# Batch 0's key maxima among the convolution's matmuls, the last batch's first attention in batch 0's tile loop, and wider gaps between the tile loops' maxima

## The chip, the core and the metric

The kernel runs on one core of a Trainium2 chip. Five engines of the core work side by side, each with its own instruction queue: PE (TensorE, matmuls), DVE (VectorE), ACT (ScalarE), POOL (GpSimd) and SP (SyncE, which here issues DMA transfers). They wait for each other through semaphores. Matmuls write to PSUM, which has eight banks of 512 float32 per partition. The metric is the device time of one execution in microseconds (us).

## What is computed

Four batches of 750 rows with 128 channels go through a tower. Cut to its frame:

```python
h = tok(x)                      # per-position softmax taps applied to x, conv of 31 taps to 512
                                # channels, SELU, product with W2 -> 720 rows of 128 per batch
h = h + attn0(layernorm(h))     # causal attention, 720 rows, inner width 64
h = h + ffn0(layernorm(h))
h = h + attn1(layernorm(h))     # 720 queries against 7200 keys and values of the batch
h = h + moe(layernorm(h))       # 64 experts, top 6, and two shared ones
```

`attn1` is the part that the change is about: scores of 720 queries with 7200 keys, softmax over the keys, weighted sum of the values, a product with `fc_w`, the residual and a layer norm.

## The kernel before

Sizes: `B` = 4 batches, `T` = 720 rows = `R` = 6 blocks of `P` = 120; `KEYS` = 7200 keys = `NCH` = 14 chunks of `CH` = 512 and a tail of 32; a tile of the tile loop is 128 keys, so 56 tiles and the tail.

**The convolution.** For every batch PE runs 48 quarters of (mostly) 12 matmuls of 128x360 (lines L1507 to L1509 in `conv`). Four quarters are one product; there are three products p = 0, 1, 2 for each of four channel groups. When a product ends, DVE combines it (`product_done`, L1074 to L1084) and for p = 1 and p = 2 runs a chain of SELU steps with ACT in its middle (`selu`, L1061 to L1065). After each quarter stand side steps, placed by `side_steps(b)`: the next batch's taps (`mix`: logits, band transpose L1423, apply L1426), the last batch's `down` (product with W2, L1437) and that batch's first attention (`attn`, L1458 to L1485, with the statistics, L1102 and L1111, on DVE). Each engine goes through the same list in the same order. All of logits, band, apply and `down` write to one PSUM bank, number 3; `shared_turns` gives each use a number and lets PE wait until the last user's reader (DVE or ACT) is done with the bank. The statistics' square root is done by POOL (`power_of_variance`, L665 to L668), and ACT's `norm` (L806) waits for it.

**Between convolution and tile loops** (an interlude): PE runs `down` of batch 3, then the maxima of batch 0, which are 84 matmuls 120x512 of all queries with all keys (`maximum_of`, L1607, banks 7, 6 and 4 in turn) with a DVE maximum over the 512 keys behind each (L1186), and between them the first attention of batch 3 (`LAST_ATTN_STEPS`). Meanwhile SP loads the keys and values of batch 0, POOL splits each chunk into a high and a low float16 part (`split`, L706 to L709), and SP transposes the values by DMA. The maxima are the softmax shifts (`shifts`), so the first tile waits for all of them.

**The tile loops.** There is one for each batch. For a tile, PE makes the scores of 128 keys with 720 queries (`key_scores`: L1628/1629 high, L1632 with the low key part, L1637 the shift), ACT takes the exponential (L873 to float16, L874 in float32), DVE subtracts for the low part (`low_part`, L1179), and PE weighs the values (`weigh`: L1654/1655 with the high part, L1658 with the low part, which waits for L1179). PE runs `key_scores(t+1)` before `weigh(t)`. Beside the tiles of batch b, PE and DVE make the 84 maxima of batch b + 1 in bank 4 (three for two tiles), and each loop has `beside` steps on all engines: in loop 0 `END` (batch 3's remaining layers: x L1549 and query L1552 on PE), in loops 1 to 3 `POST` (the previous batch's fc, norm and router). PE meets the waits in program order, so an instruction behind a waiting one waits too.

After the four loops the MoE products follow; the change does not touch them.

Of the kernel before, what the change touches and what calls it, by code (L numbers as in the profile page):

```python
# [73 lines left out]
DOWN, ATTN, MIX = "down", "attn", "mix"  # L74
# [6 lines left out]
LAST_ATTN_STEPS = ATTN_STEPS[1:-6]  # L81
# [41 lines left out]
def shared_turns():  # L123
# [50 lines left out]
END_STEPS = [("dve", "sum", 0, 1), ("dve", "sum", 1, 2), ("dve", "stats", 0, 3), ("dve", "stats", 1, 4),  # L174
             ("dve", "stats", 2, 5), ("act", "norm", 0, 7), ("act", "norm", 1, 8), ("dve", "add", 0, 9),
             ("dve", "add", 1, 10), ("dve", "stats", 3, 11), ("dve", "stats", 4, 12), ("dve", "stats", 5, 13),
             ("act", "norm", 2, 15), ("act", "norm", 3, 16), ("pe", "x", 0, 17), ("act", "x", 0, 18),
             ("pe", "x", 1, 19), ("act", "x", 1, 20), ("pe", "query", 0, 21), ("act", "query", 0, 22),
             ("dve", "query", 0, 23), ("pe", "query", 1, 24), ("act", "query", 1, 25), ("dve", "query", 1, 26)]
END, POST = "end", "post"  # L180
# [13 lines left out]
def beside(b, engine=None, tile=None, pair=None):  # L194


    steps = [(0, e, t, None, (END, B - 1, what, k)) for e, what, k, t in END_STEPS]
    for n in range(B):
        last = n + 1 == B
        steps += [(n + 1, e, None if last else t, i if last else None, (POST, n, what, k))  # L200
                  for e, what, k, t, i in POST_STEPS]
    return [x for n, e, t, i, x in steps if (b is None or n == b) and e == engine
            and (tile is None or t == tile) and (pair is None or i == pair)]
# [6 lines left out]
def uses(b, tile):  # L210

    return len([0 for n in range(b) for _ in beside(n, "pe")]) + len(
        [0 for n in range(tile) for _ in beside(b, "pe", n)])
# [46 lines left out]
def tower(nc, d, out):  # L260
    ctx = ExitStack()
    with ctx:
# [36 lines left out]
        zero6 = sb("zero6", [P, R])  # L299
        eps = sb("eps", [P, R])  # L300
# [21 lines left out]
        for n in range(2):  # L322
# [72 lines left out]
        kf = [region_c.take(CH) for _ in range(2)]  # L395
        vf = [region_c.take(CH) for _ in range(2)]
# [21 lines left out]
        assert region_c.at <= keys_at  # L418
        region_c.at = 0
# [20 lines left out]
            post_full post_free klo_ready v_split mx_ps mx_free shift_ready  # L440
# [44 lines left out]
        def attn_banks(b):  # L485

            return 4 if b + 1 < B else 0
# [29 lines left out]
        def _(sp):  # L517
# [28 lines left out]
            def turn(b, c, u):  # L546

                at = slice(4 * c, 4 * c + 4) if isinstance(c, int) else bass.ds(c * 4, 4)
                sp.wait_ge(s["v_split"], CHUNKS * b + 2 + c)
                sp.dma_start_transpose(v_hi[b % 2][:, at, 0:C], vt[u][:, 0]).then_inc(s_vt[u], 16)  # L550
                sp.dma_start_transpose(v_lo[b % 2][:, at, :], vt[u][:, 1]).then_inc(s_vt[u], 16)

            def load(b, c, u, at):

                sp.wait_ge(s["klo_ready"], 2 + CHUNKS * b + c)
                sp.dma_start(kf[u], d["k"][b, :, at]).then_inc(s_kf[u], 16)
                if b or not isinstance(c, int) or c > 1:
                    sp.wait_ge(s["v_split"], CHUNKS * b + c)
                sp.dma_start(vf[u], d["v"][b, :, at]).then_inc(s_vf[u], 16)

            for b in range(B):

                if b >= 1:
                    sp.wait_ge(s["klo_ready"], 2 + CHUNKS * (b - 1) + 1)
                    sp.wait_ge(s["v_split"], CHUNKS * (b - 1) + 1)
                sp.dma_start(kf_tail, d["k"][b, :, KT * KW:]).then_inc(s_tail, 16)
                sp.dma_start(vf_tail, d["v"][b, :, KT * KW:]).then_inc(s_tail, 16)
                for c in range(2):
                    load(b, c, c, slice(c * CH, (c + 1) * CH))

                if b == 0:

                    sp.wait_ge(s["prod_full"], 3 * MC * B)
                if b == 1:

                    sp.wait_ge(s["shared_full"], len(SHARED))
                sp.wait_ge(s["v_split"], CHUNKS * b + 1)
                sp.dma_start_transpose(v_hi[b % 2][:, KT:KT + 1, 0:C], vt_tail[:, 0]).then_inc(s_vt_tail, 16)
                sp.dma_start_transpose(v_lo[b % 2][:, KT:KT + 1, :], vt_tail[:, 1]).then_inc(s_vt_tail, 16)
                with sp.Fori(1, NCH // 2) as c2:  # L580
                    for u in range(2):
                        load(b, 2 * c2 + u, u, bass.ds(sp.snap(c2 * (2 * CH) + u * CH), CH))
                        turn(b, 2 * c2 + u - 2, u)
                for c in range(NCH - 2, NCH):
                    turn(b, c, c % 2)
# [39 lines left out]
        def _(pool):  # L625
# [47 lines left out]
            for n in range(3 * (B - 1)):  # L673
                power_of_variance(n + 1)
# [3 lines left out]
            for b in range(B):  # L678
                kh, kl = k_hi[b % 2], k_lo[b % 2]
                if b == 1:  # L680

                    pool.wait_ge(s["shared_full"], len(SHARED))
                    ones_columns(b)
# [14 lines left out]
                def split(c2, u):  # L698
                    at = bass.ds(c2 * (2 * CH) + u * CH, CH)
                    pool.wait_ge(s_kf[u], 16 * ((NCH // 2) * b + c2 + 1))  # L700
                    pool.wait_ge(s_vf[u], 16 * ((NCH // 2) * b + c2 + 1))
                    if b or not isinstance(c2, int) or c2:

                        pool.wait_ge(s_vt[u], 32 * ((NCH // 2) * b + c2))
                    pool.wait_ge(s["ones_ready"], 1)
                    own.link(g.tensor_copy(kh[:, at], kf[u]))  # L706
                    g.tensor_tensor(kl[:, at], kf[u], kh[:, at], ALU.subtract).then_inc(s["klo_ready"], 1)
                    own.link(g.tensor_copy(vt[u][:, 0], vf[u]))
                    g.tensor_tensor(vt[u][:, 1], vf[u], vt[u][:, 0], ALU.subtract).then_inc(s["v_split"], 1)  # L709

                if b == 0:

                    for c in range(NCH):
                        split(c // 2, c % 2)
                        if c == 1:
                            power_of_variance(3 * (B - 1) + 1)

                            pool.wait_ge(s["prod_full"], 3 * MC * B)
                            ones_columns(0)
                else:  # L720
                    done = 3 * (B - 1) + 1 if b == 1 else 3 * B + 2 * (b - 2)
                    tiles = [t for e, what, k, t, *_ in (END_STEPS if b == 1 else POST_STEPS)
                             if (e, what) == ("dve", "stats") and k % 3 == 2]
                    for c in range(NCH):
                        split(c // 2, c % 2)
                        for n, t in enumerate(tiles):
                            if t // 4 == c:

                                power_of_variance(done + n + 1)
# [25 lines left out]
        def _(act):  # L755
# [120 lines left out]
            def step(kind, b, what, k):  # L876
                (end if kind == END else post)(b, what, k)
# [44 lines left out]

            for what, k in LAST_ATTN_STEPS:
                attn(B - 1, what, k)
# [60 lines left out]
        def _(dve):  # L985
# [172 lines left out]

            for what, k in MIX_ALONE:
                mix(0, what, k)  # L1160
            dve.wait_ge(s["const_in"], CONST_IN)
            for b in range(B):
                for m, p, quarter, steps in layer_order(b):
                    if quarter == 3:
                        product_done(b, m, p)
                    for kind, at, what, k in steps:
# [4 lines left out]
                        if kind == DOWN:  # L1171
                            down(at, k)
            for k in range(2):
# [8 lines left out]
            def maximum_of(b, c, r):  # L1182
                dve.wait_ge(s["mx_ps"], MAXIMA * b + 1 + R * c + r + 1)

                bk = (7, 6, 4)[r % 3] if b == 0 else 4
                v.tensor_reduce(mxk[:, r, bass.ds(c + 1, 1)], bank(bk, P), AX, ALU.max).then_inc(s["mx_free"], 1)  # L1186

            def prepare(b, c, part):

                for r in ((0, 1), (2,), (3, 4), (5,))[part]:  # L1190
                    maximum_of(b, c, r)

            def prepare_tail(b):
                dve.wait_ge(s["mx_ps"], MAXIMA * b + 1)
# [3 lines left out]
            def shifts(b):  # L1198

                dve.wait_ge(s["mx_free"], 1 + MAXIMA * (b + 1))  # L1200
                own.link(v.tensor_reduce(nm[:], mxk, AX, ALU.max, negate=True))
                for r in range(R):
# [667 lines left out]
```

## Time and profile before

| | us |
|---|---|
| three runs | 1646.83, 1650.11, 1660.38 (median 1650.11) |
| the profiled execution | 1647.7 |
| its span on the core | 1645.9 |

| engine | busy us | share of the span |
|---|---|---|
| PE | 1529.1 | 93% |
| DVE | 1052.4 | 64% |
| ACT | 721.6 | 44% |
| POOL | 559.5 | 34% |

A busy PE is a PE with a matmul in its pipeline; a matmul's end overlaps the next one's start, so the distance from start to start is what an added matmul costs. The stretches of the span, read from the first instruction of each stage: the convolution of batch 2 runs from 283.6 to 406.9 us and of batch 3 to 517.8, the interlude to 605.3, tile loop 0 to 757.1, loop 1 to 930.8, loop 2 to 1104.1, loop 3 to 1244.4, and then the MoE products to the end.

### The profile page before, as it was taken

The page shows a single profiled execution, that of the slowest core. Times are in us where ns is not written, and L with a number is a line of the kernel's source. Part 1 is how long each engine was busy: PE and PEld are TensorE (multiplying, and loading weights), DVE is VectorE, ACT ScalarE, POOL GpSimd, SP SyncE. Part 2 cuts the span into 40 slices and gives each one's busy share as a digit, 9 for nine tenths or more (in the row PEclk, how much of TensorE's full clock was granted, in tenths as well). Part 3 has the DMA queues.
Part 4 walks back from the last instruction along what each step waited for, and adds up shares of the span by engine and source line. Part 5 has one row for each costly group of instructions (what it writes and reads, how often), then busy time and mean ns, then how long its engine had stood idle before and what let it go on. Part 6 is the DMA issues. An engine that isn't in the chain of part 4 may idle for free. (4 is left out here: it accounts for less than half of the span.)

```text
span 1645.9 us, 30649 instructions
## 1 busy us (share of the span) xinstructions
PE 1529.1 (93%) x11598; PEld 1018.1 (62%) x11598; DVE 1052.4 (64%) x2087; ACT 721.6 (44%) x1269; POOL 559.5 (34%) x603
## 2 busy tenths in 40 slices
PE   2889998998997789999998999899999999999998
PEld 2556765765665447777777777678885444444444
DVE  4755545545234887776867777765565876877766
ACT  2231222222122126555554555456665665465554
POOL 2110001001004834602370235100795654555555
PEclk9999999999999879999999999999999999999999
DMA  8320100100001733602240223100122443344443
GB/s 218 89 89 23 29 26 17 29 26 21 1 1 53 184 88 78 143 1 73 59 123 21 65 72 94 37 23 2 54 85 88 131 130 92 123 136 132 138 130 107
DMA packets 142651, 124.74 MB, mean 76 GB/s; under 512 B 86613, under 2 KB 123949, under 8 KB 141485
## 3 DMA queue, kind: packets, MB, share of 16 engines
q1 hardware_dynamic: 127053, 110.62, 24.8%
q0 software_dynamic: 1152, 8.39, 1.6%
q10 hardware_dynamic: 14304, 3.81, 1.2%
q8 instruction: 92, 1.51, 0.4%
q14 instruction: 50, 0.41, 0.1%
HBM read 102.54 MB, written 5.28 MB: 66 GB/s over the span
## 5 line engine op out<-in xcount | busy, mean ns | idle before, releaser
L1186 DVE TENSOR_REDUCE region_c<-ps 120x1 f32<-120x512 f32 x336 | 225.6, 688 | 110.3 <-PE ps L1607 107.0
L873 ACT ACTIVATE region_c<-ps 128x720 f16<-128x720 f32 (+1 forms) x228 | 175.3, 769 | 274.5 <-PE ps L1637 274.5
L745 POOL TENSOR_TENSOR region_k<-region_c,region_k 128x480 f16<-128x480 f32 x198 | 217.1, 1100 | 174.0 <-ACT region_k L960 173.9
L1179 DVE TENSOR_TENSOR region_c<-ps,region_c 128x720 f16<-128x720 f32 (+1 forms) x228 | 206.1, 904 | 90.4 <-ACT ps L874 86.5
L1507 PE MATMUL ps<-region_k 128*128 128x360 f16 (+1 forms) x752 | 240.6, 320 | 5.2 <-ACT m L852 5.2
L1509 PE MATMUL ps<-region_k 128*128 128x360 f16 (+1 forms) x752 | 240.0, 319 | 0.0
L1508 PE MATMUL ps<-region_k 128*128 128x360 f16 (+1 forms) x752 | 239.7, 319 | 0.0
L665 POOL TENSOR_TENSOR vare<-mv,eps 120x6 f32<-120x6 f32 x20 | 4.0, 198 | 631.3 <-DVE mv L1111 631.3
L1654 PE MATMUL ps<-region_k,region_c 128*120 128x129 f16 (+1 forms) x1368 | 179.9, 221 | 0.0
L1655 PE MATMUL ps<-region_k,region_c 128*120 128x128 f16 (+1 forms) x1368 | 179.2, 220 | 0.0
L874 ACT ACTIVATE ps<-ps 128x720 f32<-128x720 f32 (+1 forms) x228 | 174.5, 766 | 0.0
L1655 PEld LDWEIGHTS ps<-region_k,region_c 128*120 128x120 f16 (+1 forms) x1368 | 159.8, 134 | 15.6 <-issue 0.6
L1654 PEld LDWEIGHTS ps<-region_k,region_c 128*120 128x120 f16 (+1 forms) x1368 | 164.2, 134 | 7.1 <-issue 0.3
L1356 DVE SCALAR_TENSOR_TENSOR ps<-ps,gates 128x480 f32<-128x480 f32 x192 | 127.9, 666 | 56.6 <-PE ps L1734 34.3
L960 ACT ACTIVATE region_k<-region_c 128x480 f16<-128x480 f32 x198 | 118.8, 600 | 79.9 <-DVE region_c L1362 79.4
L1607 PE MATMUL ps<-region_k,region_b 128*120 128x512 f16 x336 | 134.4, 411 | 19.0 <-DVE region_c L1186 12.3
L1732 PE MATMUL ps<-region_b,region_k 128*128 128x480 f16 x396 | 147.0, 371 | 3.7 <-DVEq L1364 2.2
L1733 PE MATMUL ps<-region_b,region_k 128*128 128x480 f16 x396 | 146.8, 371 | 0.0
L1734 PE MATMUL ps<-region_b,region_k 128*128 128x480 f16 x396 | 146.7, 370 | 0.0
L1628 PE MATMUL ps<-region_b,region_k 128*128 128x360 f16 (+1 forms) x456 | 142.9, 319 | 1.1 <-DVE region_c L1186 1.1
L1629 PE MATMUL ps<-region_b,region_k 128*128 128x360 f16 (+1 forms) x456 | 142.8, 319 | 0.0
L954 ACT ACTIVATE region_k<-ps 128x480 f32<-128x480 f32 x198 | 111.7, 564 | 70.6 <-PE ps L1734 70.3
(232 smaller groups left out, 2730.6 us busy)
## 6 DMA issues: line engine op xcount, KB each, us to landing
gates<-gates_dram SPq DMA_DIRECT2D x384, 120.0 KB, 2.8
region_c<-in_k SPq DMA_DIRECT2D x56, 256.0 KB, 2.7
region_c<-in_v SPq DMA_DIRECT2D x56, 256.0 KB, 2.9
region_c<-in_WcT POOLq DMA_DIRECT2D x8, 1024.0 KB, 6.4
region_c<-in_experts SPq DMA_DIRECT2D x18, 352.0 KB, 2.9
gates<-band_dram SPq DMA_DIRECT2D x26, 189.0 KB
region_k<-region_c SPq DMA_TRANSPOSE x120, 2.8
region_c<-in_xw SPq DMA_DIRECT2D x26, 63.0 KB
```

Of the source, the lines that this page charges most:

```text
L745: g.tensor_tensor(a_lo[u], ac[u], a_hi[u], ALU.subtract).then_inc(s["a_lo_ready"], 1)
L873: a.activation(halves(p_hi[u][0:parts]), st, ACT.Exp).then_inc(s["p_hi_ready"], 1)
L874: a.activation(st, st, ACT.Exp).then_inc(s["exp_sum"], 1)
L1179: v.tensor_tensor(halves(p_lo[u][0:parts]), two(2 * u, parts), halves(p_hi[u][0:parts]), ALU.subtract).then_inc(s["lo_ready"], 1)
L1186: v.tensor_reduce(mxk[:, r, bass.ds(c + 1, 1)], bank(bk, P), AX, ALU.max).then_inc(s["mx_free"], 1)
L1507: mm(o, wh[:, m, j], xh[:, j:j + w], start=(j == 0), stop=False)
L1508: mm(o, wh[:, m, j], xl[:, j:j + w], start=False, stop=False)
L1509: last = mm(o, wl[:, m, j], xh[:, j:j + w], start=False, stop=(j == n - 1))
L1654: mm(sums(r), ph, vh, start=False, stop=False, skip_group_check=True)
L1655: mm(sums(r, C), ph, vl, start=False, stop=False, skip_group_check=True)
L1732: mm(o, wh[:, bass.ds(sq * 128, 128)], xh, start=True, stop=False)
L1733: mm(o, wh[:, bass.ds(sq * 128, 128)], xl, start=False, stop=False)
```

## The change

It has three parts.

1. Batch 0's 84 maxima and the one over the tail leave the interlude. They become side steps of the convolution, one in each quarter from quarter 6 of batch 2 to quarter 42 of batch 3, and use the shared bank 3. For them POOL copies one key chunk at a time to float16 (`stage_keys`: `k16`, one buffer, new `CAST` instructions 128x512 and DMA issues on POOL's queue), in program order with `power_of_variance`.
2. The first attention of batch 3 leaves the interlude too. It becomes `SOLO` steps in batch 0's tile loop (tiles 0 to 44) on bank 5. Half of `END` moves from loop 0 to loop 1. Keys and values of batches 0 and 1 are loaded and split in turn (`ITEMS`), and batch 0's tiles wait for their own chunk only. `down` of batch 3 stands behind the first `key_scores`.
3. In the tile loops the first and second maximum of an even tile, which were around `weigh`, now stand inside `key_scores(t+1)` and inside `weigh(t)`; on DVE the second comes behind the `beside` steps and no longer ahead of them (`prepare_second`).

```diff
+def max_steps(b):
+    if b not in (B - 2, B - 1):
+        return []
+    if b == B - 2:
+        return [(6 + n, n) for n in range(R * NCH // 2)]
+    return [(n - R * NCH // 2, n) for n in range(R * NCH // 2, R * NCH + 1)]
 def side_steps(b):
+    steps += [(at, (MAX, 0, "max", n)) for at, n in max_steps(b)]
+    if b == B - 1:
+        steps.append((steps[-1][0] + 2, (MAX, 0, "shift", 0)))
 def shared_turns():
-            if what not in ("logits", "band", "apply", "h"):
+            if what not in ("logits", "band", "apply", "h", "max"):
...
+            def stage_keys(c):
+                if c:
+                    pool.wait_ge(s["shared_full"], SHARED[MAX, 0, "max", R * c - 1][0])
+                g.tensor_copy(k16[:, 0:n], src).then_inc(s["k16_ready"], 1)
+                pool.wait_ge(s["k16_ready"], c + 1)
+                if c + 1 < NCH:
+                    pool.dma_start(kf[0], d["k"][0, :, (c + 1) * CH:(c + 2) * CH]).then_inc(s["k16_in"], 16)
+            for b in range(1, B):
+                work = [(at + 0.25, "power", 3 * (b - 1) + x[3] + 1) for at, x in side_steps(b) if x[2] == "stats"]
+                work += [(at - 0.5, "keys", n // R) for at, n in max_steps(b) if n % R == 0]
+                for _, what, n in sorted(work):
...
+            def first_maximum(n):
+                pe.wait_ge(s["k16_ready"], n // R + 1)
+                _, bk, left, _ = SHARED[MAX, 0, "max", n]
+                pe.wait_ge(s[left[0]], left[1])
+                    last = mm(bank(bk, P), q_hi[:, 0, n % R * P:(n % R + 1) * P], k16, start=True, stop=True)
+                last.then_inc(s["shared_full"], 1)
...
-            prepare_tail(0)
-            for k in range(2):
-                down(B - 1, k)
-            for c in range(NCH):
-                for u in range(2):
-                    for r in range(3 * u, 3 * u + 3):
-                        maximum_of(0, c // 2, c % 2, r)
-                    for what, k in LAST_ATTN_STEPS[2 * c + u:2 * c + u + 1]:
-                        attn(B - 1, what, k)
...
                 key_scores(b, 0, 0)
                 zero_sums(True)
+                if b == 0:
+                    for k in range(2):
+                        down(B - 1, k)
+                    pe.wait_ge(s["prod_free"], 3 * MC * B)
+                    pe.wait_ge(s["dve_read"], SHARED[DOWN, B - 1, "h", 1][3])
...
-                            key_scores(b, 8 * i + t + 1, (t + 1) % 2)
-                        if b + 1 < B:
-                            maximum_of(b + 1, i, u, (0, 2, 3, 5)[t % 4])
-                        weigh(b, 8 * i + t, t % 2)
-                            if t % 2 == 0:
-                                maximum_of(b + 1, i, u, (1, None, 4)[t % 4])
+                            key_scores(b, 8 * i + t + 1, (t + 1) % 2, row=early)
+                        if third and t % 2:
+                            maximum_of(b + 1, *third)
+                        weigh(b, 8 * i + t, t % 2, row=second if t % 2 == 0 else None)
```

The instruction order shows the places. First PE in the convolution of batch 2, at the end of quarter 13, before the change: the last conv matmul (L1509), a band transpose (L1423, bank 3), a score of the attention (L1472), the next quarter.

```order
L1509 MATMUL ps<-region_k 128x361
L1423 MATMUL ps<-ident,gates 126x96 [waits dve_read,band_in0]
L1423 MATMUL ps<-ident,gates 126x96 x3
L1472 MATMUL ps<-region_c 120x120 [waits t_free,s_free]
L1507 MATMUL ps<-region_k 128x361
```

The same place after it, with the lines of the changed file (conv L1687 to L1689, maximum L1662, band L1588, score L1637):

```order
L1689 MATMUL ps<-region_k 128x361
L1662 MATMUL ps<-region_c,region_b 120x512 [waits dve_read,k16_ready]
L1588 MATMUL ps<-ident,gates 126x96 [waits dve_read,band_in0]
L1588 MATMUL ps<-ident,gates 126x96 x3
L1637 MATMUL ps<-region_c 120x120 [waits t_free,s_free]
L1687 MATMUL ps<-region_k 128x361
```

A maximum now stands at the end of the quarter, directly ahead of the band transpose, and both wait for bank 3 through `dve_read`.

Second, POOL's queue around quarter 35 of batch 2, before: one reciprocal root of the variance (L665 to L668) follows the other.

```order
L668 TENSOR_TENSOR nbias<-zero,nbias 120x6 [waits pool_own]
L665 TENSOR_TENSOR vare<-mv,eps 120x6 [waits norm_done,var_ready]
L666 TENSOR_TENSOR rstd<-vare,power 120x6 [waits pool_own]
L667 TENSOR_TENSOR nbias<-mv,rstd 120x6 [waits pool_own]
L668 TENSOR_TENSOR nbias<-zero,nbias 120x6 [waits pool_own]
```

After: the four steps of a root (L725 to L728) stand between the issue of a key chunk's DMA (L746) and the copy of that chunk to float16 (L743).

```order
L746 DMA region_c<-in_k 128x512 [waits k16_ready]
L725 TENSOR_TENSOR vare<-mv,eps 120x6 [waits norm_done,var_ready]
L726 TENSOR_TENSOR rstd<-vare,power 120x6 [waits pool_own]
L727 TENSOR_TENSOR nbias<-mv,rstd 120x6 [waits pool_own]
L728 TENSOR_TENSOR nbias<-zero,nbias 120x6 [waits pool_own]
L743 CAST region_c<-region_c 128x512 [waits shared_full,k16_in]
L746 DMA region_c<-in_k 128x512 [waits k16_ready]
```

The copy is behind the root in the queue, and the root waits for `var_ready`, which DVE's statistics set.

Third, PE in a tile loop, at an even tile, before: the maximum (L1607) stands behind the shift matmuls (L1637) of `key_scores` and ahead of `weigh` (L1654), and the second behind the low part of `weigh` (L1658).

```order
L1629 MATMUL ps<-region_b,region_k 128x360
L1632 MATMUL ps<-region_b,region_k 128x360 x2
L1637 MATMUL ps<-region_c,ones 128x360 x2
L1607 MATMUL ps<-region_k,region_b 120x512 [waits mx_free,klo_ready]
L1654 MATMUL ps<-region_k,region_c 120x129 [waits p_hi_ready]
```

That was the first maximum; the second, a little later in the same tile, before:

```order
L1655 MATMUL ps<-region_k,region_c 120x128
L1658 MATMUL ps<-region_k,region_c 120x129 [waits lo_ready]
L1658 MATMUL ps<-region_k,region_c 120x129 x5
L1607 MATMUL ps<-region_k,region_b 120x512 [waits mx_free,klo_ready]
L1628 MATMUL ps<-region_b,region_k 128x360 [waits lo_ready]
```

It stood behind all of `weigh`, next to the following `key_scores`.

After: the first maximum (L1820) stands between the high and low parts of `key_scores` (L1845, L1850), and the second between the high and the low part of `weigh` (L1882, L1887).

```order
L1845 MATMUL ps<-region_b,region_k 128x360
L1820 MATMUL ps<-region_k,region_b 120x512 [waits mx_free,klo_ready]
L1850 MATMUL ps<-region_b,region_k 128x360 x2
L1855 MATMUL ps<-region_c,ones 128x360 x2
L1881 MATMUL ps<-region_k,region_c 120x129 [waits p_hi_ready]
```

It has moved ahead of the four matmuls of the low part and the shift. The second maximum after the change:

```order
L1882 MATMUL ps<-region_k,region_c 120x128
L1820 MATMUL ps<-region_k,region_b 120x512 [waits mx_free,klo_ready]
L1887 MATMUL ps<-region_k,region_c 120x129 [waits lo_ready]
L1887 MATMUL ps<-region_k,region_c 120x129 x5
L1844 MATMUL ps<-region_b,region_k 128x360 [waits lo_ready]
```

The second has moved ahead of the six low-part matmuls, and no longer stands behind the wait for `lo_ready`.

## Rows read from the trace of the kernel before

**Rows 1.** Windows by stage: stretch, length, busy PE, PEld, DVE, ACT, POOL, PEclk, DMA.
```profile
283.60:406.90 123.30, 118.09 (x791) 81.62 (x790) 61.83 (x185) 28.39 (x70) 6.20 (x12) 1.00 0.10 25
406.90:517.80 110.90, 108.44 (x727) 74.27 (x725) 41.70 (x133) 22.39 (x57) 14.21 (x25) 1.00 0.02 6
517.80:605.30 87.50, 64.74 (x260) 35.56 (x259) 69.04 (x153) 14.08 (x38) 51.92 (x67) 0.82 0.61 147
605.30:757.10 151.80, 150.76 (x1571) 117.39 (x1571) 112.17 (x177) 86.76 (x129) 45.30 (x56) 0.99 0.29 60
757.10:930.80 173.70, 163.21 (x1661) 126.48 (x1659) 126.04 (x233) 90.99 (x138) 53.66 (x68) 0.99 0.27 67
```

**Rows 2.** Timeline, end of the convolution: start, duration, instruction, [idle before <-releaser].
```profile
517.78 0.32 PE L1509 MATMUL ps<-region_k 128*128 128x360 f16 x1
...
520.45 0.53 DVE L1065 SCALAR_TENSOR_TENSOR region_k<-region_c 128x360 f32<-128x360 f32 x1
...
521.03 2.88 PE L1437 MATMUL ps<-w_sb,region_k 128*120 128x128 f32 x24 [2.33 <-DVE region_k L1065]
...
524.79 2.85 PE L1437 MATMUL ps<-w_sb,region_k 128*120 128x128 f32 x24 [0.87 <-DVEq L1095]
```

**Rows 3.** Timeline, one maximum in loop 0: PE, the next matmul, DVE's reduction.
```profile
684.06 0.38 PE L1607 MATMUL ps<-region_k,region_b 128*120 128x512 f16 x1
...
684.28 0.22 PE L1654 MATMUL ps<-region_k,region_c 128*120 128x129 f16 x1
...
684.48 0.69 DVE L1186 TENSOR_REDUCE region_c<-ps 120x1 f32<-120x512 f32 x1 [0.67 <-PE ps L1607]
```

**Rows 4.** Timeline, a product end (p = 1) in batch 3's convolution, with POOL's copy.
```profile
507.62 0.32 PE L1507 MATMUL ps<-region_k 128*128 128x360 f16 x1
...
510.45 0.54 DVE L1065 SCALAR_TENSOR_TENSOR region_k<-region_c 128x360 f32<-128x360 f32 x1
510.46 0.99 POOL L706 CAST region_k<-region_c 128x512 f16<-128x512 f32 x1
...
514.43 0.61 POOL L706 CAST region_k<-region_c 128x512 f16<-128x512 f32 x1
```

**Rows 5.** Timeline, batch 2's convolution around its second statistics.
```profile
374.25 1.50 PE L1485 MATMUL ps<-region_c 120*120 120x128 f32 x12
375.58 0.32 PE L1507 MATMUL ps<-region_k 128*128 128x360 f16 x1
...
379.26 0.81 PE L1426 MATMUL ps<-gates,region_c 126*128 126x384 f32 x2
...
384.66 0.52 PE L1423 MATMUL ps<-ident,gates 96*126 96x96 f32 x4 [2.74 <-DVEq L1023]
...
385.02 0.32 PE L1507 MATMUL ps<-region_k 128*128 128x361 f16 x1
...
385.15 0.20 POOL L668 TENSOR_TENSOR nbias<-zero,nbias 120x6 f32<-120x6 f32 x1
...
388.71 0.81 PE L1426 MATMUL ps<-gates,region_c 126*128 126x384 f32 x2
...
396.14 0.39 POOL L668 TENSOR_TENSOR nbias<-zero,nbias 120x6 f32<-120x6 f32 x1
```

**Rows 6.** Timeline: the one long idle of the convolution with half clock behind it.
```profile
87.71 0.58 PE L1423 MATMUL ps<-ident,gates 96*126 96x96 f32 x2 [4.21 <-DMA region_c<-in_xw]
```

**Rows 7.** Windows behind two idle stretches, columns as in rows 1.
```profile
86.10:93.00 6.90, 5.29 (x20) 3.02 (x21) 1.03 (x1) 3.22 (x4) 2.93 (x2) 0.51 0.66 217
594.70:608.40 13.70, 12.53 (x38) 5.27 (x39) 9.32 (x21) 1.97 (x3) 2.12 (x3) 0.50 0.41 93
```

**Rows 8.** Lines of PE, batch 3's convolution: busy, mean ns | idle before.
```profile
L1485 PE MATMUL ps<-region_c 120*120 120x128 f32 x42 | 5.6, 273 | 0.0
...
L1472 PE MATMUL ps<-region_c 128*120 128x360 f32 (+2 forms) x12 | 4.0, 417 | 0.0
```

**Rows 9.** Waits, loops 1 and 2: engine line <- what for: us, times, longest.
```profile
PEld ps L1658 <- DVE region_c L1179: 16.4, 32, 1.5
...
PE ps L1658 <- DVE region_c L1179: 11.0, 17, 1.3
```

More of the change, by code:

```diff
@@ new lines @@
+SOLO_STEPS = ([("dve", "stats", 0, 0), ("dve", "stats", 1, 1), ("dve", "stats", 2, 1), ("act", "norm", 0, 4),
+               ("act", "norm", 1, 5)]
+              + [x for n, what in enumerate(("x", "query", "value")) for k in range(2)
+                 for x in (("pe", what, k, 5 + 2 * n + k), ("act", what, k, 6 + 2 * n + k))])
+for row, at in ((0, 11), (1, 16), (2, 21), (3, 26)):
+    SOLO_STEPS += [("pe", "score", row, at), ("dve", "score", row, at + 1), ("act", "score", row, at + 2),
+                   ("pe", "turn", row, at + 2), ("act", "turn", row, at + 3), ("pe", "weigh", row, at + 3),
+                   ("dve", "weigh", row, at + 4)]
@@ L183, in sum_bank @@
+for row, at in ((4, 31), (5, 38)):
+    SOLO_STEPS += [("pe", "early", row, at), ("act", "early", row, at + 1), ("pe", "score", row, at + 1),
+                   ("dve", "score", row, at + 2), ("act", "score", row, at + 3), ("pe", "front", row, at + 3),
+                   ("act", "front", row, at + 4), ("pe", "turn", row, at + 4), ("act", "turn", row, at + 5),
+                   ("pe", "weigh", row, at + 5), ("dve", "weigh", row, at + 6)]
+SOLO, END, POST = "solo", "end", "post"
 def sum_bank(c):
@@ L194, in beside @@
 def beside(b, engine=None, tile=None, pair=None):
-    steps = [(0, e, t, None, (END, B - 1, what, k)) for e, what, k, t in END_STEPS]
+    steps = [(0, e, t, None, (SOLO, B - 1, what, k)) for e, what, k, t in SOLO_STEPS]
+    steps += [(n, e, t, None, (END, B - 1, what, k)) for e, what, k, n, t in END_STEPS]
     for n in range(B):
@@ L418, in tower @@
         assert region_c.at <= keys_at
+        region_c.at = 3 * T
+        xn_l = region_c.take(R, C)[0:P]
+        v0_l = region_c.take(R, C)[0:P]
+        pr_l = region_c.take(T)[0:P]
+        assert region_c.at <= router_end
+        prT_l = xn_l.rearrange("p r c -> p (r c)")[:, 0:T]
+        yT_l, qg_l = (gates32[:, n * T:(n + 1) * T] for n in range(2))
         region_c.at = 0
@@ L588, in _ @@
+            for n in range(len(turns) - 2, len(turns)):
+                turn_of(n)
             sp.wait_ge(s["klo_ready"], 2 + CHUNKS * B)
@@ L711, in _, with split @@
-                if b == 0:
-                    for c in range(NCH):
[L714 to L729, printed above, removed]
+            def split(b, c):
+                kh, kl = k_hi[b % 2], k_lo[b % 2]
+                n = TURN[b, c]
+                u, at = n % 2, slice(c * CH, (c + 1) * CH)
+                pool.wait_ge(s_kf[u], 16 * (n // 2 + 1))
+                pool.wait_ge(s_vf[u], 16 * (n // 2 + 1))
+                if n >= 2:
+                    pool.wait_ge(s_vt[u], 32 * (n // 2))
+                pool.wait_ge(s["ones_ready"], 1)
+                own.link(g.tensor_copy(kh[:, at], kf[u]))
+                g.tensor_tensor(kl[:, at], kf[u], kh[:, at], ALU.subtract).then_inc(s["klo_ready"], 1)
+                own.link(g.tensor_copy(vt[u][:, 0], vf[u]))
+                g.tensor_tensor(vt[u][:, 1], vf[u], vt[u][:, 0], ALU.subtract).then_inc(s["v_split"], 1)
@@ L1702, in eight @@
                     for t in range(8):
+                        u = t // 4
+                        first, second, third = (((i, u, 3 * (t // 2 % 2) + k) if b + 1 < B else None) for k in range(3))
+                        early = first if t % 2 == 0 else None
                         if last and t == 7:
```

364 lines of the change are left out of this document (257 added, 107 removed).

## The prediction, as it went on record

> **What bounds the kernel now.** I read the windows by stage first, then the timelines at the joints, then the waits of the tile loops. In the windows the reader sees that PE is busy in nearly all of the convolution (118.1 of 123.3 us and 108.4 of 110.9) at full clock, and in 64.7 of only 87.5 us in the interlude, where the granted clock is 0.82 [rows 1]. So two stages are bound by PE, and the interlude is bound by what PE waits for: DVE is busy for 69.0 us there, since each maximum needs a reduction. The tile loops are bound by PE too, with 10.5 us of idle PE in loop 1 (173.7 less 163.2) and 1.0 in loop 0. The change takes away a badly filled stage and puts its matmuls where PE is already full; what counts is whether they bring waits with them.
>
> **A. The interlude goes: -76.** From the last conv matmul to the first `down` pass 3.25 us (517.78 to 521.03), the SELU chain. The two `down` take from 521.03 to 527.64, with 0.87 us between them in which PE waits for DVE to empty bank 3 [rows 2]. Those 9.9 us stay. With 0.9 for the second round trip and 0.4 for the tail's maxima that makes 11.2 us; the first `key_scores` lies under the SELU chain. 87.5 - 11.2 = 76.3.
>
> **B. The maxima's matmuls: +19.** A maximum takes 0.22 us from its start to the next matmul's [rows 3]. 84 x 0.22 + 0.6 for the tail = 19.1.
>
> **C. Waits that they bring into the convolution: +60.** All three come from one fact: the maxima share bank 3 and DVE's queue with the convolution's own steps, and PE cannot pass a waiting matmul.
>
> *C1, the bank.* From a maximum's start to the end of its reduction pass 1.11 us (684.06 to 685.17) [rows 3], and I add 0.2 for the way back, out of the 0.31 us by which 0.87 exceeds the 0.56 us addition that it waits for [rows 2]. PE itself spends 0.22 of these 1.3 us; 1.1 are idle. The order shows a maximum directly ahead of a band, an apply or a `down` at 18 places (eight bands and eight applies in batch 2, two `down` in batch 3): 18 x 1.1 = 20.
>
> *C2, product ends.* At a product with SELU, DVE's chain ends 3.4 us after the product (507.62 to 510.99) [rows 4], or 3.05 (from 517.93) [rows 2]. The reduction is queued behind it: 3.4 + 0.7 + 0.2 = 4.3 us until bank 3 is free, and the next maximum would start after 12 x 0.153 + 0.22 = 2.06 (the 24 matmuls from 375.58 to 379.26 give 0.153 for one [rows 5]). That is a wait of at most 2.2, less where an attention step of up to 1.3 us stands between (374.25 to 375.58) [rows 5]. There are 14 such ends; at 1.1 on the mean 15 us; bounds 0 and 31.
>
> *C3, keys behind the roots.* At quarter 36 the chunk's copy is queued on POOL behind the root of the second statistics. In batch 2 the quarter ends at 379.26, where the apply stands; the root ends at 385.35 [rows 5]. POOL's same copy takes 0.99 us beside a DVE step and 0.61 without one [rows 4]; I take 0.75, since DVE is free at that moment more often than not, and 0.1 to hand over: 386.2, a wait of 6.9 us. With one reduction ahead of the statistics on DVE, 7.5. At quarter 42 the same sum reads: quarter 39 ends at 388.71, quarter 42 at 395.0 (0.8 for the apply, three times 1.84), the third root at 396.53, the copy at 397.4, so 2.3, with the reduction 2.9 [rows 5]. Quarter 6 has a shorter chain, without the addition: 2 to 4, say 3. Both batches: 2 x 13.4 = 27.
>
> 20 + 15 + 27 = 62, less 2 for the idle of 2.74 us ahead of a band in batch 2 [rows 5], which the wait at quarter 36 covers. Bounds: 20, if only the two waits of 7.5 and a few of the others show, and 80, if every product end costs its 2.2.
>
> **D. The clock behind long waits: +7.** After an idle stretch of 4.21 us [rows 6] the granted clock was 0.51 for 6.9 us [rows 7]: the lower level, 1.2 of 2.4 GHz, at a cost of half that, 3.4 us. After the 2.74 us idle the next conv matmul took 0.32 us as always [rows 5]. So the two waits of 7.5 us cost 3.4 each, the others nothing. Bounds 0 and 15 (four of them).
>
> **E. Batch 3's attention in loop 0: +14.2, and -1.5.** Twelve passes of 128 columns take 1.33 us (374.25 to 375.58), 0.11 each [rows 5]; busy time reads 273 ns since ends overlap by 0.16, and a pass of 360 columns takes 417 - 162 = 0.255 [rows 8]. The attention has 42 such passes in `weigh` [rows 8], 21 transposes for it, 12 for the values and 6 for x: 81 x 0.11 = 9.0; 12 score passes and 4 query passes of 360: 4.1; 6 shorter ones: 1.1. They were in the interlude and part of A; loop 0 is full [rows 1], so here they cost in full. The 1.9 us of `END` move from loop 0 to loop 1 and cancel. Loop 0 started at half clock (0.50 up to 608.4) [rows 7]; the 3 us of it past 605.3 cost 1.5, and that goes.
>
> **F. Maxima further apart: -15.** In loops 1 and 2 PE's low part of `weigh` waits for DVE's subtraction 17 times with PE idle, 11.0 us, and its weight load 32 times more, 16.4 us, of which a running matmul covers some [rows 9]. The subtraction is late since DVE does two reductions ahead of the next steps. With one there, and the second matmul ahead of the low part, I give back 7.5 per loop, some 70% of the 10.5 idle in loop 1 [rows 1]; waits for POOL's split of keys stay as they are. Bounds 0, and -25 if nearly all of 11.0 + 16.4 goes.
>
> **Sum.** -76.3 + 19.1 + 60 + 7 + 14.2 - 1.5 - 15 = +7.5 on the profiled execution's 1647.7, 1655. That execution lies 2.4 us below the median of the runs, 1650.1, so 1657 on the median's footing.
>
> **The rivals.**
>
> *The waits are hidden.* If DVE and POOL run ahead more than I read, C is 20 and D nothing: 1657 - 47 = 1610. For it: DVE is busy in only half of batch 2's convolution and POOL in a twentieth [rows 1]. Against it: the waits are of latency and order, not of load.
>
> *The clock never settles.* This is the one on the slower side. If gaps of 1.1 us, one in about every second quarter, are enough to drop the clock, the convolution of two batches, 118 + 108 + 19 = 245 us of PE work, runs at the 0.82 that the interlude shows with its many small gaps [rows 1]: 245 x (1/0.82 - 1) = 54, instead of 7, so 1704. It decides (1667 and more) once the clock costs 17 us in place of 7, that is, once 7% of those 245 us of work run at 1.2 GHz. Against it: the clock stayed up behind the 2.74 us idle of term D [rows 5]. The Trainium skill, in "TensorE: Matmul & The Clock Gate", section "A second HAM failure mode: psum-queue depth-cycling", tells that short idles between groups of matmuls, while PSUM banks are cycled, can make the clock swing between its two levels. By that rule the price of this rival would hold throughout; the interlude's 0.82 agrees with it, the convolution's 1.00 has no such groups to show it.
>
> *The tile loops gain nothing.* The second reduction now stands behind the `beside` steps, and the next maximum waits for it, so F is 0: 1672. For it: PE meets the single bank 4 three times in two tiles either way.
>
> *Loop 0 starves.* POOL now splits two batches' chunks there: 45.3 + 51.9 us busy, with its DMA waits some 118 us [rows 1]. Less than the loop's 151.8, so I hold it off; were the first chunks late, some 20 us, 1677.
>
> **How the numbers follow.** My forecast, with its own bounds, has 0.48, the hidden waits 0.15, the clock 0.11, the tile loops 0.18, starvation 0.08. The range of 1628 to 1688 takes in the third and fourth rival and over half of the way to the first; it leaves out most of the first and of the clock's, about 0.2. One per cent, 16.5 us, is about what a measurement here can tell from no change: faster by more is below 1633.6 (the hidden waits and an edge of mine, 0.17), slower above 1666.6 (the clock, most of the tile loops' and starvation's, and my upper edge, 0.33), between them 0.50.
>
> **What would show it.** In the profile after: an interlude of about 11 us; the convolution of batches 2 and 3 at about 165 and 140 us; waits of the new maximum for POOL's copy of about 7 us at two places with half clock behind them; waits of band and apply of 1.1 us; loop 0 longer by some 12 us at full clock; loops 1 and 2 shorter by 5 to 10 us. The prediction is wrong if the convolution of the two batches grows by under 50 or over 110 us, or if loops 1 and 2 stay.

## The result, and the profile after

The changed kernel takes 1660.8 us in the median of 20 runs (1655.0 to 1665.3), the kernel before 1649.4 in as many: a ratio of 1.0065, with a 95% interval of 1.0051 to 1.0079. That is 11.4 us or 0.7% slower, against 1657 forecast. The profiled execution of the changed kernel took 1665.3 us (span 1663.4), 4.5 above its median; some 3 us of that is half clock in the convolution of batch 1 (last section), where the change adds nothing. The terms below are read from this execution and from the one of the kernel before, whose spans differ by 17.5 us.

The stages, in windows cut at the same events as [rows 1]: convolution of batches 2 and 3, interlude, loops 0 and 1 (columns as there; the granted clock follows the busy times).

```profile
288.60:468.80 180.20, 140.70 (x833) 89.99 (x831) 90.37 (x226) 28.84 (x70) 13.86 (x26) 0.93 0.10 25
468.80:616.90 148.10, 125.25 (x774) 81.64 (x772) 76.40 (x183) 22.40 (x57) 22.14 (x40) 0.95 0.11 29
616.90:630.60 13.70, 9.55 (x67) 8.10 (x66) 5.13 (x8) 1.82 (x3) 8.36 (x13) 0.88 0.21 52
630.60:794.80 164.20, 161.97 (x1661) 127.69 (x1661) 120.98 (x216) 96.11 (x156) 86.94 (x104) 1.00 0.58 124
794.80:961.20 166.40, 163.56 (x1671) 127.04 (x1670) 127.04 (x246) 95.10 (x148) 55.79 (x72) 0.98 0.33 69
```

The interlude is down from 87.5 to 13.7 us. The convolution of the two batches has grown by 56.9 and 37.2 us, and PE, busy for 96 and 98% of these stages before, is busy for 78 and 85%. Loop 0 has grown by 12.4, loop 1 has shrunk by 7.3, and loop 2 (961.2 to 1121.6) by 13. Everything behind loop 2 is as long as before, 541.8 us. Loop 2's window:

```profile
961.20:1121.60 160.40, 158.26 (x1660) 124.37 (x1659) 124.08 (x233) 90.91 (x138) 53.87 (x68) 1.00 0.28 65
```

What PE waits for in the convolution of the two batches (columns: engine, line <- what for: total us, times, longest; L1662 is the maximum, L1665 the tail's, L1588 the band, L1591 the apply, L1602 `down`; L1305 is DVE's signal behind a maximum's reduction, L743 POOL's copy of the keys), batch 2 first, then batch 3:

```profile
PE ps L1662 <- DVEq L1305: 7.5, 5, 3.1
PE ps L1588 <- DVEq L1305: 11.6, 8, 3.4
PE ps L1591 <- DVEq L1305: 8.8, 8, 1.4
PE ps L1662 <- POOL region_c L743: 9.8, 2, 7.2
PE ps L1662 <- issue: 1.8, 1, 1.8
```

```profile
PE ps L1662 <- POOL region_c L743: 10.9, 2, 7.2
PE ps L1662 <- DVEq L1305: 6.0, 6, 1.7
PE ps L1602 <- DVEq L1305: 2.3, 2, 1.4
PE ps L1665 <- POOL region_c L743: 2.3, 1, 2.3
```

The wait for "issue" is the first maximum's, at quarter 6. The 18 places of C1 are there one by one (8 + 8 + 2), with 22.7 us. Where no wait follows a maximum, the next matmul starts 0.22 us behind it, as in [rows 3]:

```profile
311.97 0.38 PE L1662 MATMUL ps<-region_c,region_b 128*120 128x512 f16 x1
312.19 0.32 PE L1687 MATMUL ps<-region_k 128*128 128x360 f16 x1
```

One wait of C3, at quarter 36 of batch 2 (timeline; compare [rows 5], where the same statistics run without a maximum behind them):

```profile
424.08 0.96 DVE L1273 TENSOR_TENSOR h<-h,rows 120x768 f32<-120x768 f32 x1
...
426.97 0.20 POOL L725 TENSOR_TENSOR vare<-mv,eps 120x6 f32<-120x6 f32 x1 [31.27 <-DVE mv L1238]
427.24 1.35 POOL L726 TENSOR_TENSOR rstd<-vare,power 120x6 f32<-120x6 f32 x1
...
429.09 0.61 POOL L743 CAST region_c<-region_c 128x512 f16<-128x512 f32 x1
429.75 0.68 PE L1662 MATMUL ps<-region_c,region_b 128*120 128x512 f16 x1 [7.18 <-POOL region_c L743]
```

POOL waits for the statistics, the key copy waits behind the root in POOL's queue, and PE stands idle for 7.18 us, though the DMA of the chunk that it wants, issued at 395.17, had landed at 398.55.

### The profile page after: what moved, and what is told of

Its sections match the earlier page's. It is cut to its first block and busy times, and to the rows that moved or that the text cites. A ratio compares the mean times of both kernels' runs of the same rounds, so it can differ in the third digit from the quotient of the medians.

```text
span 1663.4 us, 30407 instructions
## 1 busy us (share of the span) xinstructions
PE 1523.9 (92%) x11596; PEld 1016.9 (61%) x11596; DVE 1058.1 (64%) x2085; ACT 723.3 (43%) x1272; POOL 575.9 (35%) x632
## 5 line engine op out<-in xcount | busy, mean ns | idle before, releaser
L1687 PE MATMUL ps<-region_k 128*128 128x360 f16 (+1 forms) x752 | 246.8, 328 | 5.2 <-ACT m L944 5.2
L1688 PE MATMUL ps<-region_k 128*128 128x360 f16 (+1 forms) x752 | 245.9, 327 | 0.0
L1689 PE MATMUL ps<-region_k 128*128 128x360 f16 (+1 forms) x752 | 245.9, 327 | 0.0
L1336 DVE TENSOR_REDUCE region_c<-ps 120x1 f32<-120x512 f32 x252 | 173.5, 688 | 84.1 <-PE ps L1820 81.9
L725 POOL TENSOR_TENSOR vare<-mv,eps 120x6 f32<-120x6 f32 x20 | 3.9, 197 | 526.2 <-DVE mv L1238 526.2
L1882 PE MATMUL ps<-region_k,region_c 128*120 128x128 f16 (+1 forms) x1368 | 179.0, 220 | 0.0
L1882 PEld LDWEIGHTS ps<-region_k,region_c 128*120 128x120 f16 (+1 forms) x1368 | 159.9, 134 | 10.2 <-issue 0.2
L1845 PE MATMUL ps<-region_b,region_k 128*128 128x360 f16 (+1 forms) x456 | 142.5, 318 | 0.0
L1527 DVE TENSOR_TENSOR region_c<-region_k,ps 128x480 f32<-128x480 f32 x192 | 125.6, 654 | 25.9 <-ACT region_k L1081 8.8
```

The source lines that it names most:

```text
L1687: mm(o, wh[:, m, j], xh[:, j:j + w], start=(j == 0), stop=False)
L1688: mm(o, wh[:, m, j], xl[:, j:j + w], start=False, stop=False)
L1689: last = mm(o, wl[:, m, j], xh[:, j:j + w], start=False, stop=(j == n - 1))
L1882: mm(sums(r, C), ph, vl, start=False, stop=False, skip_group_check=True)
```

## The experiments

All times are medians of 4 to 10 runs, and ratios are to runs of the kernel before on the same chip (medians of 1647.1 to 1648.3 us). The changed kernel's 1660.8 was measured beside 1649.4, so differences from it are good to 1 or 2 us. No experiment does part 1 without part 2.

### Part 3 alone

The kernel before with the new order of the loops' maxima on PE and DVE, and nothing else:

```diff
-                            key_scores(b, 8 * i + t + 1, (t + 1) % 2)
+                            key_scores(b, 8 * i + t + 1, (t + 1) % 2, row=early)
...
-                        weigh(b, 8 * i + t, t % 2)
+                        weigh(b, 8 * i + t, t % 2, row=second if t % 2 == 0 else None)
```

> The kernel before with part 3 of the change alone (first maximum inside key_scores, second inside weigh, second reduction behind the beside steps); the interlude stays. Theory (step F): in the changed kernel loops 1 and 2 are 8.1 and 13.0 us shorter, the first of them with 1.9 us of END added; if the order of the maxima does that, this kernel takes 1649 - 21 = 1628, with the waits of weigh's low part for DVE's subtraction nearly gone. Rival: the loops got shorter because keys and values are split further ahead in the changed kernel; then this one stays at 1649, within 5, and the waits behind the subtraction stay.

Measured: 1624.6 us, ratio 0.985 (0.983 to 0.987), 23.7 below the kernel before. The loops, in windows:

```profile
605.50:755.10 149.60, 149.35 (x1572) 117.31 (x1571) 111.92 (x179) 86.66 (x129) 45.31 (x56) 0.99 0.30 61
755.10:917.30 162.20, 159.99 (x1659) 125.49 (x1659) 125.47 (x234) 90.82 (x138) 53.64 (x68) 0.99 0.31 71
917.30:1081.00 163.70, 161.47 (x1659) 126.22 (x1659) 125.91 (x233) 90.82 (x138) 53.69 (x68) 0.98 0.30 67
```

Loops 0 to 2 are 2.2, 11.5 and 9.6 us shorter. The 11.0 and 16.4 us of [rows 9] have become (L1668 is the low part of `weigh` in this file):

```profile
PEld ps L1668 <- DVE region_c L1179: 0.8, 2, 0.4
...
PE ps L1668 <- DVE region_c L1179: 0.5, 2, 0.2
```

So the order alone does it, and the changed kernel is this one plus parts 1 and 2, which cost 1660.8 - 1624.6 = 36 us. (The expectation's 8.1 us for loop 1 is 7.3 in the windows above.)

### Which of the three moves

Part 3 moves the first maximum, the second, and DVE's second reduction. Each of the next three takes one back; no run makes one of them alone.

```diff
-                            key_scores(b, 8 * i + t + 1, (t + 1) % 2, row=early)
-                        if third and t % 2:
-                            maximum_of(b + 1, *third)
+                            key_scores(b, 8 * i + t + 1, (t + 1) % 2)
+                        if third:
+                            maximum_of(b + 1, *(third if t % 2 else first))
```

> The kernel of e1_tiles_only with the first maximum back behind key_scores, so that of part 3 the second maximum inside weigh and DVE's order are left. Theory (the second maximum, behind the wait for the low part, was late by the length of that wait, and the third reduction after it pushed DVE's subtraction back): most of the 23.7 us gain stays, 1630 or less. Rival: the first maximum's earlier place frees DVE before the subtraction: under half of the gain stays, 1637 or more.

Measured: 1650.6, ratio 1.0019 (1.0009 to 1.0029): nothing is left of the gain. The expectation was wrong, and the rival has the time but not the cause: the subtraction is no longer waited for (0.5 us in loops 1 and 2). Instead the two maxima on bank 4 now have only the high part of `weigh` between them, and PE waits for the first one's reduction 57 times in loops 1 and 2 and 25 times, 5.0 us, in loop 0 (L1613 is the maximum in this file):

```profile
PE ps L1613 <- DVE region_c L1186: 11.9, 57, 0.5
...
PEld ps L1613 <- issue: 21.7, 67, 0.8
```

These rows are of loops 1 and 2, which take 171.3 us each, 2 less than in the kernel before; loop 0 takes some 8 us more than there.

Next, DVE's old order with PE's new one:

```diff
+                for r in ((0, 1), (2,), (3, 4), (5,))[part]:
+                    maximum_of(b, c, r)
```

> The kernel of e1_tiles_only with DVE's old order, both reductions ahead of the beside steps; PE as in e1_tiles_only. Theory: the gain is PE's order, so it stays within 4 us: 1625 to 1629. Rival: the beside steps behind two reductions make fc and the router late (2.6 us behind the fc addition in loops 1 and 2 of the kernel before) and take 6 us or more back: 1631 and above.

Measured: 1642.0, ratio 0.996 (0.995 to 0.998): 17 of the 23.7 us are lost, the rival. DVE in loop 1, with the second reduction (864.73) ahead of the router's steps (L1270 to L1272):

```profile
863.43 0.68 DVE L1186 TENSOR_REDUCE region_c<-ps 120x1 f32<-120x512 f32 x1
864.73 0.69 DVE L1186 TENSOR_REDUCE region_c<-ps 120x1 f32<-120x512 f32 x1 [0.62 <-PE ps L1607]
865.34 0.54 DVE L1270 TENSOR_REDUCE den<-region_c 120x6 f32<-120x384 f32 x1
865.91 0.19 DVE L1271 RECIPROCAL rden<-den 120x6 f32<-120x6 f32 x1
866.14 0.56 DVE L1272 TENSOR_TENSOR region_c<-region_c,rden 120x384 f32<-120x384 f32 x1
866.73 0.91 DVE L1179 TENSOR_TENSOR region_c<-ps,region_c 128x720 f16<-128x720 f32 x1
```

DVE idles 0.62 us for the second maximum, with the router's steps queued behind it, and then they stand ahead of the subtraction (866.73). In the new order they fill that idle time, and the second reduction follows them without a wait, as in the kernel with part 3 alone:

```profile
856.98 0.68 DVE L1186 TENSOR_REDUCE region_c<-ps 120x1 f32<-120x512 f32 x1
857.58 0.55 DVE L1274 TENSOR_REDUCE den<-region_c 120x6 f32<-120x384 f32 x1
...
858.98 0.69 DVE L1186 TENSOR_REDUCE region_c<-ps 120x1 f32<-120x512 f32 x1
```

Last, the second maximum back behind `weigh`:

```diff
-                        weigh(b, 8 * i + t, t % 2, row=second if t % 2 == 0 else None)
+                        weigh(b, 8 * i + t, t % 2)
+                        if second and t % 2 == 0:
+                            maximum_of(b + 1, *second)
```

> The kernel of e1_tiles_only with the second maximum back behind weigh; the first stays inside key_scores, and the second reduction behind the beside steps. Theory (what counts is the distance of two maxima on the one bank 4, and that no reduction stands ahead of a late subtraction): the first and second are now 13 matmuls or more apart, but the second and third get nearer, some 1.2 us, and the second reduction falls next to the following subtraction, as in the kernel before: about half of the 23.7 us gain goes, 1636. Rival: the first maximum's place alone makes the gain: 1628 or less.

Measured: 1628.0, ratio 0.987 (0.983 to 0.990), four runs from 1621.8 to 1634.5. The rival, with DVE's order beside it: the first maximum's place and DVE's order make 19 of the 23.7 us in the medians, and the second's place cannot be told from nothing here. Loops 1 and 2 take 163.0 and 162.2 us, against 162.2 and 163.7 with part 3 alone. The slowest of these runs, the profiled one, has two stretches of half clock in the convolution, which this edit doesn't touch (last section).

### Parts 1 and 2: two key buffers

```diff
-                if c:
-                    pool.wait_ge(s["shared_full"], SHARED[MAX, 0, "max", R * c - 1][0])
+                if c > 1:
+                    pool.wait_ge(s["shared_full"], SHARED[MAX, 0, "max", R * (c - 1) - 1][0])
...
-                work += [(at - 0.5, "keys", n // R) for at, n in max_steps(b) if n % R == 0]
+                work += [(at - 6.5, "keys", n // R) for at, n in max_steps(b) if n % R == 0]
```

> The changed kernel with two float16 key buffers, so that POOL copies a chunk six quarters ahead, before the roots of the variance. Theory (C3 and D): the waits of the maximum for POOL's copy, 23 us in all with the tail's, vanish, and with them most of the half clock behind them, some 7 us: 1661 - 30 = 1631. Rival: the statistics and the SELU chain that made POOL late still hold DVE up, so the next reduction takes the wait over, and half at most goes: 1646 or more.

Measured: 1643.1, 17.7 below the changed kernel: between the two, nearer to the rival. All waits for POOL's copy are gone. Batch 3's convolution gains by it (134.3 for 148.1 us, granted clock 1.00). In batch 2 DVE takes them over (176.6 for 180.2), and the half clock did not go there either: 0.92, for 0.93. The same place, quarter 36 of batch 2 (L1663 is the maximum, L1592 the apply):

```profile
415.59 0.69 DVE L1302 TENSOR_REDUCE mx<-ps 120x1 f32<-120x512 f32 x1
416.43 0.96 DVE L1274 TENSOR_TENSOR h<-h,rows 120x768 f32<-120x768 f32 x1
416.49 0.40 PE L1663 MATMUL ps<-k_more,region_b 128*120 128x512 f16 x1 [1.57 <-DVEq L1306]
417.43 1.26 DVE L1230 BATCH_NORM_STATS2 stats<-h 120x6 f32<-120x128 f32 x6
...
419.27 0.69 DVE L1302 TENSOR_REDUCE mx<-ps 120x1 f32<-120x512 f32 x1
...
420.16 1.62 PE L1592 MATMUL ps<-gates,region_c 126*128 126x384 f32 x2 [3.27 <-DVEq L1306]
```

The maximum starts at 416.49, behind 1.57 us for the last reduction in place of 7.18 for POOL. But its own reduction (419.27) is behind the statistics, and the apply waits 3.27 us for bank 3, where it waited 1.00 in the changed kernel.

### The maxima in the middle of the quarter

```diff
                     last = mm(o, wl[:, m, j], xh[:, j:j + w], start=False, stop=(j == n - 1))
+                    if middle is not None and j == 4 * quarter + 1:
+                        first_maximum(middle)
```

> The changed kernel with each maximum in the middle of its quarter (after 6 of 12 conv matmuls) in place of its end, and its reduction ahead of the product's end on DVE. Theory (C1 and C2): a band, an apply or a down now stands 0.9 us away from the maximum on either side, so of 26 us of bank waits some 8 stay, and of 15 us at product ends some 10: 1661 - 23 = 1638. Rival: bank 3 is simply used too often, and each wait moves half a quarter along: 1661, within 4.

Measured: 1645.5, 15.3 below the changed kernel: two thirds of the 23 us expected, and not the rival. Band, apply and `down` wait five times in place of 18, for 7.4 us in place of 22.7; the waits for POOL's copy stay (23.6 us with the tail's).

### Both

The two edits above together.

> The changed kernel with two key buffers and the maxima in the middle of the quarter. Theory: both gains add, since they are waits at different places: 1661 - 30 - 23 = 1608, below the kernel before by 41, and the granted clock of the convolution of batches 2 and 3 is back at 0.99 or more. Rival: the waits stand for one limit (DVE's latency per maximum), so the second remedy adds under 8 us to the better one alone.

Measured: 1624.4, ratio 0.985 (0.983 to 0.987): 36.4 below the changed kernel, a little more than the 17.7 + 15.3 of the two. They add, as waits at different places do, which refutes the rival, but to 36 and not 53, since each brought less than expected. The granted clock is 0.98 in batch 2 and 0.99 in batch 3. With it parts 1 and 2 are worth nothing: the kernel with part 3 alone takes the same 1624.6.

### Three banks

On top of it, maxima in banks 3, 5 and 7 in turn, in the quarters in which the attention leaves 5 and 7 free:

```diff
+def max_bank(n):
+    q = (n + 6) % QUARTERS
+    if 14 <= q < 22:
+        return (5, 7, 3)[q % 3]
+    if 35 <= q < 44:
+        return (5, 7, 3)[q % 3]
+    return 7 if q in (22, 23) and q % 2 else 3
```

> The kernel of e4_both, with maxima spread over banks 3, 5 and 7 in turn where the attention leaves 5 and 7 free (quarters 14 to 23 and 35 to 43 of both batches), bank 3 elsewhere. In e4_both PE still waits some 37 us in the convolution of batches 2 and 3, some 20 of it in those quarters. Theory (the single bank ties PE to DVE's latency): those waits go, 1624 - 18 = 1606, or lower with the clock. Rival: PE waits there for what the bands and applies themselves need (DVE held up by statistics and SELU), so the bank does not matter: 1624, within 5.

Measured: 1610.2, ratio 0.978 (0.976 to 0.980), near the theory and away from the rival: 14 below the last, 38 below the kernel before, and the fastest kernel of this study. The convolution of batches 2 and 3, with the granted clock nearly back:

```profile
282.20:434.60 152.40, 134.85 (x833) 88.20 (x831) 90.64 (x226) 28.66 (x70) 14.45 (x27) 0.97 0.12 29
434.60:561.40 126.80, 119.08 (x775) 79.49 (x772) 77.60 (x183) 22.41 (x57) 20.23 (x38) 1.00 0.10 26
```

The stages of the kernel before and the maxima's own matmuls would be 123.3 + 110.9 + 19.1 = 253 us; it is 279, and was 328 in the changed kernel.

### Loop 0 without the attention

```diff
+SOLO_STEPS = [x for x in SOLO_STEPS if x[1] in ("stats", "norm")]
```

> The changed kernel without the products of batch 3's first attention in loop 0 (its x, query, value, scores, transposes and weighing are left out; its statistics and norm stay). Theory (step E): loop 0 is bound by PE, so it gets shorter by the 14.2 us that these matmuls take from start to start: 1661 - 14 = 1647. Rival: loop 0 waits for POOL's splits of two batches or for DVE; then it gets shorter by under 6 us: 1655 or more.

Measured: 1646.1, 14.8 below the changed kernel. In the profiled executions loop 0 takes 146.9 us in place of 164.2:

```profile
628.60:775.50 146.90, 146.15 (x1564) 115.44 (x1563) 111.32 (x180) 84.67 (x124) 86.95 (x104) 1.00 0.67 138
```

PE is busy for all but 0.8 us of it, and for all but 2.2 in the changed kernel, with POOL at 87 us in both: the loop is bound by PE, and neither POOL nor the loads hold it up.

## Why the prediction was right, step by step

The forecast of 1657 was 4 us low, inside the range. Term by term, in the profiles of the two kernels:

| step | forecast | measured | where |
|---|---|---|---|
| A, interlude | -76.3 | -73.8 | windows, 87.5 to 13.7 |
| B, maxima's matmuls | +19 | +18 | 84 times 0.216 us to the next matmul's start where no wait follows, and the tail |
| C, waits | +60 | +61 (22.7 + 13.5 + 24.8), 55 net | waits of PE: bank; product ends; POOL's copy, with 1.8 of "issue"; net of the waits that went |
| D, clock | +7 | +11 to +15 | conv matmuls' distances above 0.153 us; half of all PE work at half clock |
| E, attention in loop 0 | +12.7 | +14.6 | loop 0 against part 3 alone: 164.2 - 149.6 |
| F, order of the maxima | -15 | -23.7 | part 3 alone |

The sum is closer than its terms, and that is luck in part: A, the convolution (B to D) and E came out some 14 us dearer than forecast, and F 8.7 us cheaper.

**A** was right but for 2.5 us: the clock is 0.88 in what is left, so the first steps behind the convolution run in part at the lower level.

**B to D** together were forecast at 86 us, and the convolution grew by 94.1. PE's waits there grew by 55 (62.2, where the kernel before had 7.5), the matmuls took 18, the clock up to 15. The rest is about 5, and an estimate gives that for the matmuls that run out in front of a wait: 19 maxima at 0.40 us in place of 0.22, and ten more conv matmuls at 0.32 in place of 0.15. The stage times of 165 and 140 us that the prediction names make only 71 us of growth and do not fit its own terms; the terms held, the stage times did not.

**C** was right in its three parts: 20, 15 and 27 forecast, 22.7, 13.5 and 24.8 measured. That refutes the rival of the hidden waits (20 in all). One bound failed: a product end cost 3.1 us, at most 2.2 forecast. POOL's six waits were 1.8, 7.2 and 2.7 in batch 2 and 3.7, 7.2 and 2.3 in batch 3, for 3, 7.5 and 2.9. But the sum of the waits is not what taking them away gives: the two-buffer kernel shows that in batch 2 the wait at quarter 36 hid one for bank 3.

**D** had the right sign, the wrong places and half the size. I expected two stretches of 6.9 us, behind the waits of 7.5, and nothing behind shorter ones. My price was misread too: in the 6.9 us of [rows 7] PE worked for 5.29, since the idle ends at 87.71, so a stretch cost 2.6 us and not 3.4. There are eight stretches in these two batches. In seven of them the conv matmuls lose 1.3 to 1.7 us, in one 0.3; PE works for 30 us in all eight, so that the whole cost is 15 at most. Six stand behind waits of 1.3 to 3.7 us. The rival of the unsettled clock is thereby refuted in size (15 us, not 54), not in kind, and not by far from the 17 us at which it would have decided.

**E** held in kind: loop 0 is bound by PE, and leaving the products out gave 14.8 us back. The rival of the starving loop is refuted by the same run; the 118 us that the prediction gives POOL there stand in no row, and it was busy for 87. In size E was about 4 us low: with the 1.9 us of `END` that left, loop 0 should have grown by 10.8, and it grew by 14.6. The products take 15.0 us there from start to start, and PE idles 1.5 us more than without them; the rest is open. Loop 1, where half of `END` went, is 166.4 us against 162.2 with part 3 alone, with two stretches at half clock of 3.3 to 3.4 us for one there. Loop 2 is 3.3 us shorter than with part 3 alone, and that is the clock: it was 1.00 throughout in the changed kernel, and there it stood at half for 6.8 us with PE busy, which costs 3.4:

```profile
1007.90:1014.70 6.80, 6.80 (x36) 4.83 (x35) 2.49 (x3) 1.43 (x2) 4.69 (x7) 0.50 0.89 175
```

**F** is the term that was mis-sized most, by 8.7 us, still within its bound of -25; the rival by which the tile loops gain nothing is refuted. I gave back 70% of the idle time in loop 1. The waits behind the subtraction went to almost nothing, and so did two waits for the fc addition, 2.6 us in all, which I had not priced; loop 0 gained 2.2. Of its mechanism one half fails: the second maximum's place ahead of the low part brings nothing that these runs can tell. What counts is the first maximum's place together with DVE's order.

The main verdict stands as forecast: a stage of 87 us was taken away, and its 84 maxima brought back 94 us in the place that they went to, since PE then waited for DVE and POOL in a stage that had only 7.5 us of waits. That the whole is only 0.7% slower is owed to part 3, which has nothing to do with parts 1 and 2.

## What to carry to other kernels

Work moved out of a badly filled stage into a full one costs its own time there, and each wait that it brings stops the full engine too; count the users of the buffer (here one PSUM bank) and what stands ahead in the queues of the engines that free it. Spread such work evenly, away from other users of its bank, or over several banks, and load its operands one step further ahead than they are needed; here that turned a loss of 36 us against part 3 alone into a gain of 14. Two uses of one bank want the reader's whole latency between them (here a use directly behind a maximum mostly waited 0.9 to 1.4 us), and short steps of the reader belong where it would wait, not behind.

## What the hardware showed that was not expected

The granted clock fell behind waits much shorter than the 4.21 us of [rows 6]. Windows behind a wait of 3.1 us, behind two waits of 1.2 and 1.3 us with only the maximum between them, and behind one of 2.7 us in batch 1:

```profile
317.70:320.60 2.90, 2.90 (x11) 1.50 (x10) 0.69 (x1) 0.00 (x0) 0.00 (x0) 0.50 0.11 15
409.30:412.40 3.10, 3.10 (x12) 1.58 (x11) 1.26 (x4) 0.00 (x0) 0.00 (x0) 0.51 0.32 86
263.90:269.00 5.10, 5.10 (x19) 2.55 (x17) 0.00 (x0) 2.79 (x7) 0.02 (x1) 0.50 0.00 0
```

All three are at the lower of the two levels, 0.50 or 0.51. The start of the second in PE's timeline (idle before in brackets; the last matmul takes 0.51 us in place of 0.32):

```profile
406.90 0.40 PE L1662 MATMUL ps<-region_c,region_b 128*120 128x512 f16 x1 [1.19 <-DVEq L1305]
408.62 0.89 PE L1591 MATMUL ps<-gates,region_c 126*128 126x384 f32 x2 [1.32 <-DVEq L1305]
...
410.20 0.51 PE L1687 MATMUL ps<-region_k 128*128 128x360 f16 x1
```

The third stands behind a wait of 2.7 us for a band in batch 1 that all 11 profiles of this study have in the same place, 2.7 us long in each. The clock fell behind it in two of them, this one and the one with the second maximum back behind `weigh`, and stayed up in the other nine. So a wait of this length does not decide by its length alone. Such a stretch costs some 2.5 us; it may be part of the changed kernel's spread, 1655.0 to 1665.3 us in 20 runs, but only one of these has a trace, so that is not shown.
